# Moving first-tile vector work to later chunks, loading a table ahead, and reordering the last tile's end

**Profile.** The page is one execution under the profiler, slowest core; times in us unless marked ns, Lnnn a source line. Parts: engine busy times, 40 slices in busy tenths (PEclk is TensorE's granted clock), DMA queues, the critical chain, the costliest instruction groups (busy, mean ns, idle before and its releaser), DMA issues.

```text
span 578.8 us, 9893 instructions
## 1 busy us (share of the span) xinstructions
PE 538.7 (93%) x3594; PEld 332.5 (57%) x3594; DVE 484.8 (84%) x922; ACT 454.0 (78%) x724; POOL 225.2 (39%) x189
## 2 busy tenths in 40 slices
PE   4879999999999999999999999989999999999985
PEld 3645556655565655755566555656557565665542
DVE  4799797998879897997979989799888989699871
ACT  2775788887887878878888878879788788897771
POOL 6684432543235331544226432354224532154200
PEclk9998999999999999999999999999999999999995
DMA  6860007100061003500072000720025000620000
GB/s 187 292 239 18 4 1 255 57 1 3 33 233 46 3 2 133 178 1 3 2 236 75 1 3 2 255 56 2 2 62 221 12 2 2 194 100 1 4 1 19
DMA packets 27377, 42.56 MB, mean 74 GB/s; under 512 B 2504, under 2 KB 17920, under 8 KB 25152
## 3 DMA queue, kind: packets, MB, share of 16 engines
q1 hardware_dynamic: 27040, 41.77, 21.9%
q10 hardware_dynamic: 288, 0.16, 0.1%
HBM read 26.82 MB, written 2.25 MB: 50 GB/s over the span
## 4 chain that ended last, share of the span: by engine, by line
PE 60%; DVE 17%; ACT 15%; issue 6%; DMA 1%; SPq 1%; POOL 0%; ACTq 0%; DVEq 0%; POOLq 0%
PE y L428 15%; PE gate_up L370 8%; PE gate_up L372 7%; PE gate_up L371 7%; ACT probs L686 6%; PE values_misc L474 5%; DVE row_max L901 5%; DVE u_buf L891 3%; DVE probs L910 3%; PE values_misc L444 3%; DVE row_max L902 3%; PE scores L444 2%; PE values_misc L485 2%; DVE s_buf L896 2%; PE scores L463 2%
## 5 line engine op out<-in xcount | busy, mean ns | idle before, releaser
L1081 POOL TENSOR_TENSOR aw_buf<-s_buf,comb_all 128x512 f32<-128x512 f32 x128 | 168.2, 1314 | 257.4 <-DVE s_buf L896 179.7
L428 PE MATMUL y<-aw_buf,dn_t 128*128 128x512 f32 x256 | 138.2, 632 | 0.0
L370 PE MATMUL gate_up<-xn_hi,gu_lo 128*128 128x512 f32 x256 | 131.6, 514 | 4.8 <-ACT s_buf L662 3.3
L686 ACT ACTIVATE probs<-probs 128x768 f32<-128x768 f32 x128 | 106.6, 844 | 17.6 <-DVE probs L910 17.6
L896 DVE SCALAR_TENSOR_TENSOR s_buf<-s_buf,u_buf 128x512 f32<-128x512 f32 x128 | 111.8, 873 | 4.3
L662 ACT ACTIVATE s_buf<-gate_up,gate_bias 128x512 f32<-128x512 f32 x128 | 87.6, 685 | 23.2 <-PE gate_up L372 18.8
L372 PE MATMUL gate_up<-xn_hi,gu_hi 128*128 128x512 f32 x256 | 101.3, 396 | 0.0
L371 PE MATMUL gate_up<-xn_lo,gu_hi 128*128 128x512 f32 x256 | 101.0, 394 | 0.0
L668 ACT ACTIVATE u_buf<-gate_up,up_bias 128x512 f32<-128x512 f32 x128 | 87.7, 685 | 2.5 <-PE gate_up L372 2.5
L910 DVE TENSOR_TENSOR probs<-scores,bias 128x768 f32<-128x768 f32 x64 | 60.7, 949 | 16.5 <-PE scores L463 16.4
L632 ACT COPY values_misc<-bias 128x768 f32<-128x768 f32 x64 | 51.4, 804 | 24.4 <-DVE row_max L902 22.1
(11 more groups left out here) (116 smaller groups left out, 679.3 us busy)
## 6 DMA issues: line engine op xcount, KB each, us to landing
comb_all<-comb_dram SPq DMA_DIRECT2D x16, 1024.0 KB, 6.8
q_rows<-qk_hi SPq DMA_DIRECT2D x16, 256.0 KB, 6.0
k_rows<-qk_hi SPq DMA_DIRECT2D x16, 256.0 KB, 6.0
x_in<-in_x SPq DMA_DIRECT2D x8, 256.0 KB, 3.2
probs<-in_gu_t SPq DMA_DIRECT2D x8, 256.0 KB, 5.1
bias<-dist_dram SPq DMA_DIRECT2D x4, 512.0 KB, 6.1
q_rows<-qk_lo SPq DMA_DIRECT2D x8, 256.0 KB, 6.0
k_rows<-qk_lo SPq DMA_DIRECT2D x8, 256.0 KB, 5.5
```

The lines of the kernel that those rows point to most:

```text
L370: nc.tensor.matmul(dst, lo, rhs_hi, start=True, stop=False)
L428: nc.tensor.matmul(Y.ps[:], dn_t[:, k, :], aw_buf[:, k % AW_SLOTS, :], start=False, stop=False).then_inc(slot_free, 1)
L686: nc.scalar.activation(p, p, ACT.Exp).then_inc(probs_ready, 1)
L1081: nc.gpsimd.tensor_tensor(aw_buf[:, k % AW_SLOTS, :], s_buf[:, k % SU_SLOTS, :], comb_all[:, k // 2, :], ALU.mult).then_inc(weighted, 1)
```

**Timings so far.**

| | before |
|---|---|
| median of 3 runs | 577.95 us (577.71 to 580.91) |
| the profiled execution's own time | 580.64 us |
| span in its profile | 578.8 us |
| mean granted TensorE clock | 0.987 |
| TensorE matmul busy | 538.7 us, 93% of the span |
| VectorE busy | 484.8 us, 84% |
| ScalarE busy | 454.0 us, 78% |
| GpSimd busy | 225.2 us, 39% |

**Computes.**

```python
xn = _layernorm(x)
# attention
q, k, v = (heads of xn @ Wq.T + bq, xn @ Wk.T + bk, xn @ Wv.T + bv)
sim = einsum('bhid,bhjd->bhij', q, k) + bias[rp_bucket].transpose * SCALE + causal
a = softmax(sim) @ v            # heads joined again
a = a @ Wo.T + bo
# experts
combine = softmax of the 4 largest router logits, 0 for the other experts
gate, up = split(einsum('nd,ejd->nej', xn, gate_up_proj) + gate_up_proj_bias, 2)
gate, up = minimum(gate, 7), clip(up, -7, 7)
act = (up + 1) * gate * sigmoid(1.702 * gate)
y = einsum('ned,ne->nd', einsum('nei,edi->ned', act, down_proj) + down_proj_bias, combine)
return x + a + y
```

**Change tried.** Four edits. In the first tile the weight splits 4 to 7 move from VectorE's iterations 2, 4, 6, 8 to 4, 6, 8, 10, and the normalising of the second tile's x from iteration 7 to 12. Before the first chunk ScalarE runs a one-column Silu, which loads its table, where before the first real Silu loaded it. In the last tile one `down` and `transpose_heads(1)` leave group 6 and come after group 7's scores and group 6's weighted values, ahead of the last `weigh_values(7)`.

```diff
@@ tensor, body(t, last), for grp in range(8)
-                    if grp < 6 or last and grp == 6:
+                    if grp < 6:
                         down(next(late))
...
                         transpose_heads(0)
-                    if grp == 6:
+                    if grp == 6 and not last:
                         transpose_heads(1)
                 if not last:
                     pe.wait_ge(S[1].free, pr.released(S[1]))
                     gate_up(0)
+                else:
+                    down(next(late))
+                    transpose_heads(1)
                 weigh_values(7)
@@ scalar, ahead of the first tile
             copy_qk(1, UP)
+            load_table(ACT.Silu)
             act.wait_ge(biases_ready, 1)
             gate_up(0)
@@ vector, body(t, last), for k in range(first_chunk(t), CHUNKS)
-                    if t == 0 and k in (2, 4, 6, 8):
-                        split_gu(k // 2 + 3)
-                    if t == 0 and k == 7:
+                    if t == 0 and k in (4, 6, 8, 10):
+                        split_gu(k // 2 + 2)
+                    if t == 0 and k == 12:
                         normalise()
```

**Predicted.** TensorE was taken to bound the kernel over the span, but VectorE the first tile from 22 to 48 us. 1.5 us there plus 0.9 in the last tile made 2.4 off 577.95: 575.5 us, range 573.0 to 577.6.

**After the run.** The kernel needs nearly the same time, 0.4% less.

| | before | after |
|---|---|---|
| median of 22 runs each | 579.11 us (577.57 to 583.17) | 577.03 us (575.51 to 577.76) |
| ratio | | 0.996, 95% interval 0.995 to 0.997 |
| the profiled execution's own time, span | 580.64, 578.8 us | 577.58, 575.7 us |
| mean granted clock in it | 0.987 | 0.993 |

What follows compares the result with a forecast made beforehand.

Steps and rivals of the forecast that it cites:

- The order itself: Last tile: moved down and transposition fill TensorE's 1.87 us wait for exponents; about 0.4 us remains as gain.
- TensorE's clock in the tail: Last tile: with the gap filled, the clock should fall later in the tail; 0.5 us more, by estimate.
- VectorE bounds the first tile, so one split less saves 0.6 to 0.7 us: First tile, chunks up to 10: each split comes one step later, so these chunks run one split, 0.6 to 0.7 us, earlier.
- The normalising: First tile: its 2.08 us leave the VectorE-bound stretch; back at chunk 12 it eats 1.0 to 1.5 us.
- the prediction's way to the other side: First tile, chunk 12: normalising delays row maxima, ScalarE's seeds and TensorE by its full 2 us, clock dropping there; time 579.5 us.
- If TensorE waits less, its clock may hold, worth up to 1.7 us: First tile, 40 to 48 us: mean clock 0.79 may hold if TensorE waits less; up to 8 times 0.21, 1.7 us.
- I count nothing: Early table load: first Silu about 0.5 us earlier, but TensorE next waits 0.82 us for k's rows; no gain counted.
- The 1.5 us forecast for VectorE's moves: First tile: net gain from moving splits and normalising out of the VectorE-bound stretch, after normalising's return at chunk 12; 1.5 us.

**Why the prediction came out, and which steps of it did not.**

The prediction said 575.5 us, 2.4 less than the 577.95 measured first: 1.5 us from VectorE's moves in the first tile, nothing from the early table load, 0.9 us from the last tile. The ratio of 0.996 (0.995 to 0.997) is 2.3 us. The sum held, and that was luck: its shares did not, and their errors offset each other. (The median after, 577.03 us, is 1.5 us above the forecast, as the kernel before has a median of 579.11 us in 22 runs.)

**The main cause is the last tile's new order, and it was under-sized.** Made alone, it took the time to 0.997 of before (0.9953 to 0.9988), 1.7 us. Added to VectorE's moves it took the ratio from 1.0012 to 0.9984, and added to both first-tile parts from 0.9985 to 0.996: 1.6 and 1.4 us, each uncertain by some 1.5 us (the two intervals combined). All three agree, where 0.9 was forecast. Its two terms:

- The order itself, forecast at 0.4 us: with the order alone, the last weighted values came 5.87 us behind the first scores of group 6, against 6.36 before. That step was right, 0.49 us. In the profiled execution of the changed kernel it was hidden by a low clock (7.34 us).
- TensorE's clock in the tail, forecast at 0.5 us. What is left of the 1.4 to 1.7 us, by subtraction, is 0.9 to 1.2: this is the term that was mis-sized. Before, TensorE waited 1.87 us ahead of the last weighted values, and from 566 to 576 us its mean clock was 0.54; the output projection took 2.07 us. Two products that nobody reads, put into that wait with the order unchanged, left the clock at 1.00 to the end and the projection at 1.12 us, and the stretch from the last weighted values to the end of the span at 11.08 in place of 13.59 us in its trace (its time, 0.9985 with an interval of 0.9965 to 1.0006, does not show it by itself). Behind the last weighted values TensorE does the same work in both and waits 2.8 and 3.0 us; what differs is the duration of its products, 6.63 us added up before and 3.86 with the wait filled. In the four traces with the old order and the wait left open that stretch took 12.9 to 14.3 us, in the three with the new order 11.1 to 12.3. With the order's own gain, from group 6's first scores to the end of the span, it is 19.2 to 20.6 us against 17.9 to 18.4, and 17.4 with only the wait filled. How low the clock goes still differs by execution: 22 runs of the changed kernel have spans from 573.6 us at a mean clock of 0.997 to 575.9 at 0.993.

**"VectorE bounds the first tile, so one split less saves 0.6 to 0.7 us" was wrong.** The first split that left had stood ahead of chunk 3's row maxima, and TensorE's scores for these were ready only as the split ended. The kernel before:

```profile
26.18 0.69 DVE L931 TENSOR_TENSOR gu_lo<-probs,gu_hi 128x512 fp32r<-128x512 f32 x1
...
26.28 0.44 PE L444 MATMUL values_misc<-k_rows,q_rows 31*128 31x256 f32 x4 [0.20 <-ACT values_misc L632]
...
26.79 0.69 DVE L901 TENSOR_REDUCE row_max<-values_misc 128x2 f32<-128x512 f32 x1
```

And with VectorE's moves alone:

```profile
26.41 0.44 PE L444 MATMUL values_misc<-k_rows,q_rows 31*128 31x256 f32 x4 [0.20 <-ACT values_misc L632]
...
26.89 0.69 DVE L901 TENSOR_REDUCE row_max<-values_misc 128x2 f32<-128x512 f32 x1 [0.50 <-PE values_misc L444]
```

The split's place became a wait of 0.50 us for TensorE, and of 0.50 and 0.51 in the other two kernels with the moves whose clock stayed at 1.00 there. With the new last tile and no early load, chunk 3 (by its first row maximum) began at 27.03 us without VectorE's moves and at 27.00 with them, and chunk 7 at 40.41 and 40.40: the split that left bought nothing. The busy share over 22 to 40 us, 16.93 of 18, had hidden this; from 22 to 28 us alone VectorE was busy 5.07 of 6.00.

From 28 us on the busy share misleads in a second way: part of it is waiting inside VectorE's instructions. The kernel before, VectorE:

```profile
28.17 1.66 DVE L896 SCALAR_TENSOR_TENSOR s_buf<-s_buf,u_buf 128x512 f32<-128x512 f32 x1
29.75 0.68 DVE L901 TENSOR_REDUCE row_max<-scores 128x2 f32<-128x512 f32 x1
...
32.19 1.78 DVE L931 TENSOR_TENSOR gu_lo<-probs,gu_hi 128x512 fp32r<-128x512 f32 x1
33.89 0.68 DVE L901 TENSOR_REDUCE row_max<-values_misc 128x2 f32<-128x512 f32 x1
...
35.31 1.64 DVE L896 SCALAR_TENSOR_TENSOR s_buf<-s_buf,u_buf 128x512 f32<-128x512 f32 x1
```

and its engines from 28 to 34 us (PE, PEld, DVE, ACT, POOL, granted clock, DMA share, GB/s):

```profile
28.00:34.00 6.00, 5.72 (x30) 3.49 (x28) 5.93 (x8) 5.13 (x9) 6.00 (x5) 1.00 1.03 321
```

GpSimd is busy all 6.00 us there. A product that takes 0.69 us elsewhere takes 1.64 or 1.66, a split 1.78 in place of 0.68, while a reduction, which reads PSUM, stays at 0.68. The DMA traffic there (share 1.03) is not what stretches them: a product that starts at 65.41 us, beside a GpSimd instruction that starts at 65.12, takes 1.65 us too, with a DMA share of 0.02 from 62 to 70 us. The Trainium skill, "SBUF — State Buffer", section "SBUF: two separate sides", says that VectorE and GpSimd share a pair of SBUF ports which one instruction locks for its whole length, a VectorE instruction with two SBUF inputs among those that need it. The trace agrees with it: 1.66 against 0.69 us, and the PSUM reductions unmoved.

**The normalising did about as forecast.** With the new last tile and no early load, chunk 8 began at 44.57 us without VectorE's moves and at 42.55 with them (2.02 us sooner, for the 2.08 us of work that left), and the last maxima of chunk 14 at 63.60 and 62.53. So 0.95 us came back at chunk 12, against 1.0 to 1.5 forecast (and the full 2 us of the prediction's way to the other side), and the first scores behind the chunks came 0.9 to 1.3 us sooner wherever the moves were made.

**"If TensorE waits less, its clock may hold, worth up to 1.7 us": it held, and did not pay.** From 40 to 48 us the granted clock was 0.79 before, 0.86 with VectorE's moves alone and 1.00 in the three kernels that had another part with them. But from chunk 7 to chunk 8 nothing was gained beyond the normalising's 2.02 us. Nor did an earlier low clock cost anything that lasted: with the two first-tile parts the first tile ended at 67.14 us with the clock at 1.00 from 22 to 28 us, and at 67.24 with it at 0.73. In the second execution VectorE waited 1.70 in place of 0.50 us for TensorE's scores at chunk 3, and won 1.02 of it back by chunk 7, because its instructions were stretched less: one product took 0.98 in place of 1.66 us and one clip 0.80 in place of 1.15.

**"I count nothing" for the table load missed a path.** The first Silu started 0.55 us sooner (18.02 in place of 18.57 us), and TensorE did wait for the rows of k until 23.0 us, both as forecast; that wait merely grew from 0.82 to 1.60 us. But ScalarE also copies the combine weights, and GpSimd stood 4.05 us waiting for them in all partitions; with the early load alone it began at 27.17 in place of 27.84 us. The first tile ended 0.3 to 0.6 us sooner in three pairs of traces. The times go further in two of three pairs: the load took off 0.2 us alone (0.9997), 1.6 on top of VectorE's moves (1.0012 to 0.9985) and 1.4 on top of the moves and the new order (0.9984 to 0.996), each uncertain by 1.2 to 1.7 us.

**Open:** how much of the first tile reaches the end, and which part brings it. In traces its two parts give 1.4 to 1.6 us, but timed without the new last tile they give 0.9985 (0.996 to 1.0011). The 1.5 us forecast for VectorE's moves stand in no timing: alone they cost 0.7 us (1.0012, interval 0.9996 to 1.0028), on top of the new order 0.8 (0.997 to 0.9984), and on top of the early load they took 0.7 off (0.9997 to 0.9985), none of it clear of zero. Against the last tile's order alone (0.997) the full change adds 0.001, or 0.6 us. The clock's place in the tail moves the time by as much as this part, and these runs do not resolve it.

**What to carry to other kernels.**

When TensorE drains at the end of a kernel, look at the wait ahead of the drain: work moved into it can shorten the path a little and keep the clock up for more of what follows, and the second was worth more here (0.9 to 1.2 against 0.5 us). Before work is taken off a busy engine, look at what the instruction behind it will wait for: here TensorE's scores came no sooner, and a VectorE that is 94% busy over 18 us was not the limit where the split left. Part of such a share can also be stretched instructions: compare the duration of one shape with and without GpSimd beside it. And when one profile says that a stage gained, ask a second one before adding it to the sum: the granted clock falls in other places from one execution to the next.

**What was not expected of the hardware.**

The same program for the first tile handed over at 68.67 us in one execution and at 70.32 in another; the second had a mean clock of 0.81 from 48 to 56 us, where TensorE was busy all 8.00 us. The low clock from 22 to 28 us (0.73) cost 1.15 us at chunk 3 and only 0.10 at the end of the tile, since VectorE's instructions between were stretched less. So the price of a fall of the clock depends on where it lands, and between executions of one kernel it lands in different places.
